# Rounding on GpSimd, and an earlier transposition, in the quantised feed-forward phase

## The diff under test

Rounding the next chunk's input becomes a stage of its own, "rounded", done by GpSimd behind the fourth up tile. The transposition and copy ("xT") go between the second turn and the first down of the chunk before, ahead of the third and fourth turned tiles. GpSimd waits for the transposition before (its input buffer) and for the reciprocals, and then does four `tensor_scalar` operations where ScalarE did four activations. Its next normalisation comes behind that in its own order. Chunk 0 is still rounded by ScalarE in the phase before.

```diff
                         if (stage, j) == ("up", 1) and adds:
                             do("add", 0, c - 2)
+                        if (stage, j) == ("up", 3) and more:
+                            do("rounded", 0, c + 1)
+                        if (stage, j) == ("turn", 1) and more:
+                            do("xT", 0, c + 1)
                     if downs:
                         do("factor", 0, c - 1)
                     if more:
                         do("scales", 0, c + 1)
                     if ups:
                         do("largest", 0, c)
-                    if more:
-                        do("xT", 0, c + 1)
                     if further:
                         do("norm", 0, c + 2)
...
# ScalarE
                             if stage == "xT":
-                                if not (isinstance(c, int) and c == 0):
-                                    quant.rounded(act, c)
                                 positive(act, U.full, c * CT)
                                 XT.wait_full(act, c)
...
# GpSimd
+                            elif stage == "rounded":
+                                positive(pool, XT.full, c)
+                                pool.sem_inc(s_begun, 1)
+                                pool.wait_ge(quant.s_r1, c + 1)
+                                pool.sem_inc(s_begun, 1)
+                                for q in range(CT):
+                                    ins = pool.tensor_scalar(quant.xr[:, q, :], quant.xn[:, q, :], quant.r1[:, q:q + 1], ROUND, ALU.mult, ALU.add)
+                                ins.then_inc(quant.s_xr, 1)
```

## The computation

```python
def _act_quant(x):
    scale = 127.0 / jnp.clip(jnp.max(jnp.abs(x), axis=-1, keepdims=True), 1e-05)
    xq = jnp.clip(jnp.round(x * scale), -128.0, 127.0) / scale
    return x + jax.lax.stop_gradient(xq - x)
def _bitlinear(x, w):
    return jnp.einsum('bsi,oi->bso', _act_quant(x), _weight_quant(w))
gate = jax.nn.silu(_bitlinear(x, w_gate))      # 128 -> 512
up = _bitlinear(x, w_up)                       # 128 -> 512
return _bitlinear(gate * up, w_down)           # 512 -> 128
...
x = x + _L1_ffn_ref(_layernorm(x, axis=-1), L1_ffn_w_gate, L1_ffn_w_up, L1_ffn_w_down)
```

## The kernel as it stood

| | |
|---|---|
| median of 3 runs | 1133.46 us (1131.65 to 1134.11) |
| profiled execution, time | 1131.86 us |
| profiled execution, span | 1130.1 us |
| TensorE busy | 1030.9 us (91%) |
| VectorE busy | 838.8 us (74%) |
| GpSimd busy | 598.6 us (53%) |
| ScalarE busy | 579.0 us (51%) |
| granted TensorE clock, mean | 0.967 |

### One profiled run, no edit

How to read it: one execution, slowest core, us unless ns; L and a number is a source line. 1 busy time by engine, 2 the same in 40 slices (tenths; PEclk the granted TensorE clock), 3 DMA queues, 4 the chain that set the end, 5 groups by cost and what they waited for, 6 DMA issues and landing times. The chain is left out here.

```text
span 1130.1 us, 20697 instructions
## 1 busy us (share of the span) xinstructions
PE 1030.9 (91%) x6281; PEld 812.9 (72%) x6287; DVE 838.8 (74%) x1751; ACT 579.0 (51%) x1079; POOL 598.6 (53%) x530
## 2 busy tenths in 40 slices
PE   3799999999998799999999999999889999996665
PEld 3677777777776687787878787878678888883343
DVE  4576776767767567767676777768689999997986
ACT  2343344343343465656555656565455555554666
POOL 3540550451340156565656565655569999895332
PEclk8799999999999999999999999999989999998878
DMA  5550000000000223222222232231100000000001
GB/s 143 136 144 8 15 16 7 14 16 7 16 5 1 66 83 96 75 86 74 83 68 92 58 110 76 75 100 57 30 1 1 1 0 0 0 1 0 19 19 38
DMA packets 72422, 51.89 MB, mean 46 GB/s; under 512 B 38404, under 2 KB 57094, under 8 KB 72374
## 3 DMA queue, kind: packets, MB, share of 16 engines
q1 hardware_dynamic: 71110, 50.45, 15.4%
q10 hardware_dynamic: 1264, 0.85, 0.3%
HBM read 49.04 MB, written 2.24 MB: 45 GB/s over the span
## 5 line engine op out<-in xcount | busy, mean ns | idle before, releaser
L1091 POOL TENSOR_TENSOR act<-act,WB 128x512 f32<-128x512 f32 (+1 forms) x176 | 227.2, 1293 | 181.2 <-ACT act L1053 181.1
L1124 DVE TENSOR_TENSOR HL<-bank,HH 128x512 fp32r<-128x512 f32 x192 | 132.6, 691 | 104.0 <-ACT HH L1058 100.5
L1058 ACT CAST HH<-bank 128x512 fp32r<-128x512 f32 x192 | 112.6, 586 | 112.4 <-DVE bank L1120 103.3
L762 POOL TENSOR_TENSOR QB<-QH,one 128x512 bf16<-128x512 f32 x64 | 64.9, 1041 | 183.0 <-ACT QH L709 182.8
L1053 ACT ACTIVATE act<-bank 128x512 f32<-128x512 f32 x192 | 115.3, 600 | 58.4 <-PE bank L994 52.5
L1120 DVE TENSOR_TENSOR bank<-bank,act 128x512 f32<-128x512 f32 x192 | 132.7, 691 | 9.2 <-POOL act L1091 7.4
L1492 ACT ACTIVATE HH<-bank 128x512 fp32r<-128x512 f32 x128 | 76.7, 600 | 79.3 <-PE bank L1445 78.2
L1276 POOL TENSOR_TENSOR masked<-same,chl 128x512 fp32r<-128x512 f32 x64 | 84.2, 1316 | 17.6 <-DVE same L1267 17.6
L1546 DVE SCALAR_TENSOR_TENSOR HL<-bank,HH 128x512 fp32r<-128x512 f32 x128 | 83.4, 680 | 2.2 <-ACT HH L1492 2.1
L632 PE MATMUL bank<-st_v,PT 128*64 128x130 f32 x1024 | 74.0, 281 | 8.9 <-DVE On L825 6.8
L1525 POOL TENSOR_TENSOR acc<-acc,part 128x512 f32<-128x512 f32 x56 | 78.6, 1404 | 6.0 <-DVE part L1554 4.4
(11 more groups left out here) (251 smaller groups left out, 2609.6 us busy)
## 6 DMA issues: line engine op xcount, KB each, us to landing
WB<-wmem SPq DMA_DIRECT2D x64, 256.0 KB, 3.3
WB<-wmem SPq DMA_DIRECT2D x32, 170.0 KB
X<-in_x SPq DMA_DIRECT2D x4, 512.0 KB, 9.8
st_t<-in_ctx SPq DMA_DIRECT2D x16, 128.0 KB, 2.6
st_v<-in_ctx SPq DMA_DIRECT2D x64, 32.0 KB, 2.1
nat<-in_L_ffn_W SPq DMA_DIRECT2D x4, 512.0 KB
nat<-in_itok_BxS2xS SPq DMA_DIRECT2D x16, 128.0 KB, 3.5
nat<-in_ctx SPq DMA_DIRECT2D x16, 128.0 KB, 6.2
```

Source lines behind the costliest of these rows:

```text
L1058: act.copy(HH[0:m, v % HD, :], U2.bank(v)[0:m, :]).then_inc(s_hi, 1)
L1091: pool.tensor_tensor(act1[0:m, v % HD, :], act1[0:m, v % HD, :], WB[0:m, s % SLOTS, :], ALU.mult).then_inc(s_gated, 1)
L1124: dve.tensor_tensor(HL[0:m, v % HD, :], U2.bank(v)[0:m, :], raw(HH[0:m, v % HD, :]), ALU.subtract).then_inc(U2.free, 1)
```

## Forecast, written ahead of the run

A serial ScalarE and TensorE chain of 3.02 us was taken to bound the last phase; at most 1.6 us saved, perhaps 0.5 to 1 returned, left 0.7 us in each of seven chunks, about 5 us: 1128.5 us, range 1124 to 1135.

## On the chip

Change in run time: -0.47%.

The changed kernel took 1127.55 us (median of 6 runs, 1126.53 to 1129.70), the kernel before 1133.78 us (6 runs, 1131.40 to 1136.32). The ratio is 0.9953, 95% interval 0.9936 to 0.9969: 6.2 us faster. The profiled execution took 1128.78 us, its span 1126.9 us.

What follows compares the result with a forecast made beforehand.

Steps and rivals of the forecast that it cites:

- The forecast of 1128.5 us, 0.7 us from each of seven chunks.: Last phase: each of seven chunks gets 0.7 us shorter, about 5 us in all; faster by over 0.2% given 0.64.
- What bounds it is a serial chain over ScalarE and TensorE.: Last phase, last turned tile to next chunk's first matmul: rounding, transposes and copy take 3.02 us; VectorE waits 2.91 us.
- The change takes 1.26 us off ScalarE.: Between last turned tile and TensorE's transposes: ScalarE's rounding of 1.26 us leaves the serial chain.
- the shorter tail of the chain (at most 1.6 us): End of a chunk: with transposes and copy moved earlier, the chain saves at most 1.6 us a chunk.
- It may now miss that, or hit the small VectorE operations before it.: GpSimd's earlier normalisation may miss VectorE's requantising (3.33 us beside it, else 1.68) or hit small operations before; no gain stated.
- GpSimd's rounding at 0.7 to 1.4 us.: Rounding the next chunk's input: four quarter-size GpSimd operations estimated at 0.7 to 1.4 us, from one measured at 0.69.
- perhaps 0.5 to 1 us comes back: Before the down product and third turn, TensorE waits in order for GpSimd's rounding, giving back perhaps 0.5 to 1 us.
- The forecast's other side, 1138 us from this wait: GpSimd rounds late, TensorE stands at the transposes, each chunk loses about 0.7 us: 1138 us; slower given 0.16.
- So VectorE soon becomes the limit, at 9 to 10 us a chunk.: Last phase after the change: VectorE bounds a chunk at 9 to 10 us, against about 11.3 us before.

## Afterwards

### Why the prediction was right, and where its reasons were not

The main cause of the 6.2 us has two parts. The larger, about 4 us, is that GpSimd's normalisation of the chunk after next is released earlier and no longer stands beside VectorE's requantising (the four operations that scale and round a chunk's product before it goes down): these took 3.33 us beside it and 1.68 without. The other, 2 to 3 us, is that TensorE's clock is low for less of the phase. To tell the two apart, TensorE's gaps were filled with unused matmuls, which brought the clock to 1.00 in the five middle chunks of either order. So filled, the order before took 1131.05 us and the changed order 1127.34: 3.7 us for the first part. The filling by itself took 3.3 us off the kernel before (1134.37 beside it) and 0.2 off the changed one (1127.55): about 3 us for the second. Each has an interval of about 2 us to either side.

One profile of each gives 4.2 and 2.3 us. From the first product of the first chunk to that of the last, the trace has 72.20 us before and 67.24 after, and with the gaps filled 69.49 and 65.30. Behind that, where both orders have the same steps, the phase took 18.28 us before and 16.78 after. So the changed kernel, too, loses time to the clock (0.50 and 0.71 in its first two chunks, 0.66 in its seventh), only less.

- **The forecast of 1128.5 us, 0.7 us from each of seven chunks.** Measured 1127.55. The seven chunks became 72.20 - 67.24 = 4.96 us shorter, 0.71 us each on the mean. The remaining 1.5 us of the phase's 6.47 came behind that, where the last stretch of the trace took 9.01 us at a granted clock of 0.69 before and 7.59 at 0.93 after. That the sum came out so closely is in part luck: it had no term for the clock, and it gave the collision with GpSimd, the largest term, only an aside.
- **"What bounds it is a serial chain over ScalarE and TensorE."** The forecast joined a chain of 3.02 us from one chunk with a wait of 2.91 us from another. Behind the chain that it cites VectorE did not wait at all: its requantising of 3.33 us, begun at 1066.46, covered the chain, and the next product followed at 1069.70. VectorE waited only behind short requantisings, 1.71, 2.91 and 1.52 us in chunks with a clock of 0.83, 0.65 and 0.80, and there eight transposes that took 1.05 us at full clock took up to 1.91. With the clock held in the unchanged order, that wait was gone from the middle chunks, and they took about 10.1 us with a requantising of 3.24 to 3.27 us. So a chunk before lost time either to the wait or to the collision, which fits the alternation of long and short requantisings in the profile.
- **"The change takes 1.26 us off ScalarE."** This is the step that failed. At a held clock, leaving the rounding on ScalarE and only moving rounding, transposition and copy ahead took 1126.99 us; moving the rounding to GpSimd and leaving the transposition at the end took 1127.52; both took 1127.34. So neither the 1.26 us nor the shorter tail of the chain (at most 1.6 us) is needed for the gain. Both parts do one thing in common: the buffer that GpSimd normalises into is read sooner. The requantising then takes 1.68 us, at most 2.32 in the middle chunks, instead of 3.25. No run moved the normalisation alone; that it is what pays rests on these three runs and on VectorE's time in the chunk, which fell as far as the chunk did (next point).
- **"It may now miss that, or hit the small VectorE operations before it."** Both happened, and what the forecast said as an aside was the larger part of the gain. The requantising fell from 3.33 to 1.68 us, while the small operation behind the large reduction rose from 0.17 to 0.99 and one behind the input's reduction from 0.17 to 0.37. At full clock that is about 1.6 us gained and 1.0 given back: the chunk fell from 10.09 to 9.54 us, and VectorE's busy time in it from 9.78 to 9.22. The trace has the large reduction at 2.29 us with and without GpSimd beside it, the tensor_scalar groups at 0.17 or 0.99 and 1.68 or 3.33. The Trainium skill, "SBUF — State Buffer", section "Who interferes with whom", says that a tensor_scalar of VectorE can contend with GpSimd for a port pair that whoever issues first keeps for the whole instruction, and that a tensor_reduce on trn2 never contends. The trace agrees.
- **GpSimd's rounding at 0.7 to 1.4 us.** It took 1.41, the top of the estimate, against 1.26 on ScalarE.
- **TensorE's wait for it: "perhaps 0.5 to 1 us comes back".** TensorE waited 1.5 to 2.05 us in four of the five middle chunks, more than estimated, and most of it cost nothing: with the transposition put back to the end, where TensorE does not wait for the rounding, a chunk at held clock took 9.33 us against 9.54. The forecast's other side, 1138 us from this wait, did not come.
- **"So VectorE soon becomes the limit, at 9 to 10 us a chunk."** The number is right: 9.54 us. The limit is not VectorE alone. With one of GpSimd's operations left out (the power of the variance), the 0.82 us delay behind the large reduction vanished, and the chunk stayed at 9.55 us at full clock; the small operation ahead of the rounding was delayed instead.
- **What the forecast did not see is the clock.** Without filling, GpSimd's rounding with the late transposition took 1130.57 us, with the clock at 0.67 to 0.68 in two of the five middle chunks; the early place with ScalarE's rounding took 1133.31, with 0.84 in two of five. Filled, they took 1127.52 and 1126.99. Over all runs of each, the mean clock of the whole program was 0.957 to 0.969 before, 0.964 to 0.967 with either part alone, 0.968 to 0.973 with both, and 0.971 to 0.980 with gaps filled. So each part was enough at a held clock, and only both together kept the clock up without filling. Why that is so was not settled. In the middle chunks before, the clock fell three times from 2.4 to 1.2 GHz (near 1069.1, 1079.4 and 1089.6), each time while TensorE waited (for 2.14, 1.22 and 1.10 us); in those after, it fell once, near 1102.0, while TensorE worked, 1.1 us behind a wait of 1.34, though waits of 1.51 to 2.05 earlier had not been followed by a fall. The length of a wait alone does not decide it. With the gaps filled, and nothing else done, the 0.65 and 0.80 of the kernel before became 1.00. The Trainium skill, "TensorE: Matmul & The Clock Gate", section "HAM oscillation — how this bites in real kernels", tells of a kernel whose TensorE drops to the slower clock while it waits for DMA and starts its next work cold. The trace fits that where the clock fell in a wait, three times of four; the waits here are for other engines.

### What to carry to other kernels

Where a profile shows long waits beside a granted clock under 1, fill the gaps with unused matmuls once, as a measurement: what remains at full clock is the order's own cost, and comparing orders without that can hide what one is worth (here two parts worth 3.5 and 4.1 us at a held clock showed as 3.5 and 0.8). When a step on one engine moves, ask first which buffer it frees and which engine that starts, and beside what: here that paid, and the 1.26 us moved off ScalarE was not needed for it. Read a chain and the wait that it is to explain from the same chunk. And a delay taken away inside a ring of five engines may only move: look for it in the next small operation that runs beside the same engine.

### What the runs showed of the hardware that was not expected

- Adding work made the program faster: 11 unused matmuls in each chunk of the unchanged order raised the mean granted clock of the whole program from 0.967 to 0.977 in the profiled executions and took 3.3 us off the median.
- A tensor_scalar of VectorE on 128x4 elements, 0.17 us alone, took up to 1.04 us beside a GpSimd operation of 1.0 to 1.3 us; the reciprocal behind it took 0.18 us throughout.
- GpSimd's tensor_scalar on 128x128 took 0.37 us each, with one scalar a partition, about as long as ScalarE's activation of the same shape (0.39).
